# A Mamba-style layer with a mixture-of-experts feed-forward on one core: head and tail of a slot pipeline written out by hand, and one TensorE item moved within the slot

## The chip, the cores and the metric

One core of one Trainium2 chip. The metric is the device time of one execution in microseconds (us); three runs of the kernel before gave 3425.79, 3434.5 and 3435.41 us, median 3434.5 us.

## What is computed

For x of (4, 512, 512), in float32:

```
x1  = x  + layernorm(mamba(layernorm(x)))
out = x1 + layernorm(moe(layernorm(x1)))
mamba: proj = x @ W.T -> gate (8192) | xBC (8192+1024+1024) | dt (128 heads)
       xBC = silu(causal conv over 4 taps);  dt = softplus(dt + dt_bias);  dA = dt * -exp(A_log)
       state-space scan over tokens (128 heads of 64, state 128, 8 groups sharing B and C)
       g = y * silu(gate);  RMS norm over each group of 1024;  g @ out_w.T  (8192 -> 512)
moe:   logits = x @ gate_w.T (8 experts), the best 2, softmax of both;
       base layer x @ base_w.T + b, plus 2 * the weighted rank-16 corrections of the two experts
```

## The kernel before, in words

**Tiling.** The tokens are 4 batches of 512, four tiles of 128 each. The inner width of 8192 is cut in 64 pieces of 128 channels (two heads). A *pair* q (0 to 255) is one piece of one batch: `NPAIR` = 256. Eight pairs make a *unit* u (one group of one batch), 32 units in all. The scan is done in four chunks of 128 tokens: scores within the chunk (`within`, L564), and a product with the state carried from the chunks before (`across`, L575; the states come from `carry`, L588, and VectorE's `advance`, L969 and L974).

**Slots.** All five engines run one Python loop, `for k in SLOTS`, where `SLOTS` is -20 to 270. Slot k holds the steps that pair k, its neighbours and the side work have there, each engine in an order of its own, kept apart by semaphores. TensorE's order in slot k is: `project("x", k+2)`, `within(k)`, `turn(k+1)`, then a *third item* if the slot has one, `output(k-1)`, `across(k)`, at a unit's first slot the sum of squares, `project("g", k+2)`, `carry(k+1)`. Third items are the projections for B and C of the next unit (in slots 3 and 4 of each unit, `extra_of`, 62 of them from unit 1 on), and one-at-a-time steps of the side work, given to free slots by `open_slot`: for the next batch turning the input (`pt`), the dt product (`pd`) and the sums of decays (`pr`, `pc`, `pq`), and for the finished batch the steps of the feed-forward (`ft`, `fr`, `fl`, `ff`). A projection is 12 matmuls of 128x128 by 512 columns (L539), `output` is 12 as well (L605).

**Banks.** `project` and the side work write two PSUM banks in turn, `pA[n % 2]` by the item's number n. `bank_free(n)` waits until item n-2 has been read: for x, B and C that is the third VectorE step of the convolution (`conved`, L951), which follows ScalarE's first tap (L754). ScalarE's `silu` of the convolved tile follows. `turn(k+1)` waits for the state of pair k (`state_ok`, L974), `output(k-1)` for the high and low half of the gated product (`hi` on ScalarE, L834; `lo` on POOL, L1304).

**First batch.** Weights arrive as float32 and are split in a high and a low part (ScalarE L812 and L821, POOL L1270, VectorE L941), used, and stored to scratch for the three later batches. So ScalarE and POOL have more to do there. `raw` and `base` are the landing places of the unsplit weights.

**Head.** In slots -20 to -1 the steps of batch 0 stand one a slot: four tiles are normalised, turned and multiplied by the dt weights one after another, B and C of unit 0 projected at slots -12 and -11, then the softplus (`soft_1`, `soft_2`, `soft_3`, 11 steps on VectorE, two on ScalarE), `pr`, `pc`, `pq`, the store of the decays to scratch and their loads spread over partitions (`load_cum`). TensorE, ScalarE and VectorE first wait for all four parameter loads (`par_in`, 64).

**Tail.** Slots 256 to 270 hold the last output and sum of squares, the last `accumulate` (L1034, one for each of four banks `pO`), and the feed-forward of the last batch, its steps one slot apart.

Of the kernel before, what the change touches and what calls it, by code (L numbers as in the profile page):

```python
# [11 lines left out]
P = 128  # L12
# [26 lines left out]
SOFT = 11  # L39


def layer(nc, a, dr, out):

    with ExitStack() as ctx:
# [53 lines left out]
        e = sb("e", [P, SEQ])  # L98
        va = sb("va", [P, SEQ])
        vb = sb("vb", [P, SEQ])  # L100
        vm = sb("vm", [P, SEQ])
# [24 lines left out]
        def sems(n, name):  # L126
# [7 lines left out]
        (par_in, ffn_in, ec_in, cum_out, ec_out, consts, item, tapped, tap, conved, silued, gated, turned, xdt_ok,  # L134
# [4 lines left out]
                "par_in ffn_in ec_in cum_out ec_out consts item tapped tap conved silued gated turned xdt_ok "  # L139
# [3 lines left out]
        (i_stat, i_var, i_step, i_rstd, x_norm, x_hi, x_copy, x_lo, z_ok, soft, soft_e, soft_ln, a_exp, dt_ok, dl_ok,  # L143
         cum_ok, neg_ok, cumT_ok, ecT_ok) = (
            sem(n) for n in (
                "i_stat i_var i_step i_rstd x_norm x_hi x_copy x_lo z_ok soft soft_e soft_ln a_exp dt_ok dl_ok "
                "cum_ok neg_ok cumT_ok ecT_ok").split())
        (f_stat, f_var, f_step, f_rstd, f_scaled, x1_ok, f_norm, f_xT, rout_ok, f_top, gap_ok, f_idx, idx_ok, ex_ok,
         f_w, low_ok, lowT_ok, fo_ok, fo_scaled, f_done) = (
            sem(n) for n in (  # L150
                "f_stat f_var f_step f_rstd f_scaled x1_ok f_norm f_xT rout_ok f_top gap_ok f_idx idx_ok ex_ok "
                "f_w low_ok lowT_ok fo_ok fo_scaled f_done").split())
# [4 lines left out]
        SLOTS = range(-20, NPAIR + 15)  # L157
# [4 lines left out]
        def b_slot(u):  # L162
            return XC * (u - 1) + 3 if u > 0 else -12

        def c_slot(u):
            return XC * (u - 1) + 4 if u > 0 else -11

        extra = {}
        for u in range(UNITS):
            extra[b_slot(u)] = ("b", u)  # L170
            extra[c_slot(u)] = ("c", u)
# [6 lines left out]
        BS = GROUPS * XC  # L178
        used = set(extra)

        def open_slot(k):
            while 0 <= k < NPAIR and k in used:
                k += 1
            used.add(k)
            return k
# [10 lines left out]
        for b in range(BATCH):  # L196
            last = b == BATCH - 1
            start = NPAIR + 2 if last else BS * (b + 1) + 3
            for t in range(CH):
                n = CH * b + t  # L200
                k = start + t if last else start + 5 * t
# [4 lines left out]
                k = k + 3 if last else open_slot(k + 3)  # L206
                place(k, n, "ft")
                k = k + 1 if last else open_slot(k + 1)
                place(k, n, "fr")
                place(k + 1, n, "weigh")  # L210
                k = k + 2 if last else open_slot(k + 2)
                place(k, n, "fl")
                k = k + 1 if last else open_slot(k + 1)
                place(k, n, "ff")
                place(k + 1, n, "f_out")
        for b in range(BATCH):
            for t in range(CH):
                n = CH * b + t
                k = -16 + t if b == 0 else open_slot(BS * (b - 1) + 34 + 4 * t)
# [4 lines left out]
                k = k + 1 if b == 0 else open_slot(k + 1)  # L224
# [4 lines left out]
            k = k + 4 if b == 0 else open_slot(k + 4)  # L229
            place(k, b, "pr")  # L230
            k = k + 1 if b == 0 else open_slot(k + 1)
            place(k, b, "pc")
            k = k + 1 if b == 0 else open_slot(k + 1)
            place(k, b, "pq")
            place(k + 1, b, "store_cum")
            assert k + 1 < (-2 if b == 0 else BS * b - 3), (k, b)


        item_at, conv_at, w_at = {}, {}, {}
        for k in SLOTS:  # L240
            if is_pair(k + 2):
                item_at["x", k + 2] = len(item_at)
                conv_at["x", k + 2] = len(conv_at)
                w_at["x", k + 2] = len(w_at)
            if extra_of(k):
                item_at[extra_of(k)] = len(item_at)
                conv_at[extra_of(k)] = len(conv_at)
                w_at[extra_of(k)] = len(w_at)
            for step in ("pd", "pt", "pr", "pc", "pq", "ff", "fl", "fr", "ft"):
                if k in at[step]:  # L250
                    item_at[step, at[step][k]] = len(item_at)
            if is_pair(k + 2):
                item_at["g", k + 2] = len(item_at)
                w_at["g", k + 2] = len(w_at)
# [13 lines left out]
        for k in SLOTS:  # L268
            for which, step in ((2, "ff"), (1, "add_1"), (0, "f_stats")):
                if k in at[step]:  # L270
                    f_at["stats", which, at[step][k]] = len(f_at) + 1

# [18 lines left out]
        brought = {k: [] for k in SLOTS}  # L291
# [1138 lines left out]
```

## Time and profile before

| what | value |
|---|---|
| median of three runs | 3434.5 us |
| the profiled execution | 3443.3 us |
| its span, first to last instruction | 3441.4 us |
| TensorE busy (matmuls) | 3300.6 us, 96% |
| ScalarE, VectorE, POOL busy | 76%, 70%, 53% |
| granted TensorE clock, mean share of full speed | 0.985 |
| loads, stores | 202 GB/s mean |

The profile names engines PE (TensorE), PEld (its weight loads), ACT (ScalarE), DVE (VectorE), POOL (GpSimd), SPq (the queue that issues DMAs). "Idle before" and an arrow name what ended the engine's wait. Matmuls overlap, so of a projection of "3.01 us" the next one can start 2.85 us later.

### The profile page before, as it was taken

The numbers are of one execution on the slowest core, as the hardware profiler recorded it, in microseconds if no ns is written. First come the engines' busy times: TensorE is split into PE (matmuls) and PEld (weight loads), VectorE is DVE, ScalarE is ACT, GpSimd is POOL, SyncE is SP. The second block draws the span as 40 slices with busy tenths as digits, with TensorE's granted clock in tenths as the row PEclk, the third lists the DMA queues.
The fourth block names the chain that finished last, engine by engine and source line by source line (L and its number), as shares of the span: only waits on it lengthen the run. The fifth ranks groups of instructions, "written<-read, shape, count | busy, mean of one in ns | idle before, by whom it ended". The sixth has DMA issues, their size and how long they took to land. (4 is left out here: it accounts for less than half of the span.)

```text
span 3441.4 us, 58494 instructions
## 1 busy us (share of the span) xinstructions
PE 3300.6 (96%) x19408; PEld 2696.3 (78%) x19408; DVE 2416.5 (70%) x4143; ACT 2616.7 (76%) x5071; POOL 1822.2 (53%) x1612
## 2 busy tenths in 40 slices
PE   5999999989999999999999999999999999999995
PEld 3787888877887787887888777887888878788883
DVE  4677677777677776767667777668667777666664
ACT  3999988879877777777877776777777777777781
POOL 1677777767555444544444444545444544444443
PEclk8999999999999999999999999999999999999997
DMA  3777777767655555555665555565556555565651
GB/s 148 261 270 265 244 262 260 266 228 256 239 196 183 181 193 202 188 192 177 202 203 199 180 189 184 203 205 190 188 192 203 188 189 184 178 199 197 200 175 36
DMA packets 240168, 696.33 MB, mean 202 GB/s; under 512 B 29952, under 2 KB 67072, under 8 KB 239744
## 3 DMA queue, kind: packets, MB, share of 16 engines
q1 hardware_dynamic: 239872, 692.60, 59.2%
q8 instruction: 160, 2.62, 0.3%
q14 instruction: 136, 1.11, 0.1%
HBM read 577.13 MB, written 115.34 MB: 201 GB/s over the span
## 5 line engine op out<-in xcount | busy, mean ns | idle before, releaser
L539 PE MATMUL pA<-xT,Wc 128*128 128x512 f32 x6912 | 1742.0, 401 | 14.3 <-DVE conv L951 10.2
L539 PEld LDWEIGHTS pA<-xT,Wc 128*128 128x128 f32 x6912 | 1262.1, 189 | 268.7 <-issue 13.0
L605 PE MATMUL pO<-Wo,gT 128*128 128x512 f32 x3072 | 784.8, 404 | 12.8 <-issue 12.5
L951 DVE SCALAR_TENSOR_TENSOR conv<-pA,par,conv 128x511 f32<-128x511 f32 (+2 forms) x960 | 716.2, 746 | 59.8 <-ACT conv L754 37.0
L605 PEld LDWEIGHTS pO<-Wo,gT 128*128 128x128 f32 x3072 | 571.5, 191 | 144.6 <-issue 24.7
L1295 POOL TENSOR_TENSOR y<-y,yi 128x384 f32<-128x384 f32 x256 | 266.8, 1042 | 716.2 <-DVE yi L1017 716.1
L795 ACT ACTIVATE S<-S,tok 128x128 f32<-128x128 f32 x2048 | 627.8, 389 | 8.3
L1280 POOL TENSOR_TENSOR xw<-xdt,tok 128x384 f32<-128x384 f32 x256 | 215.5, 842 | 523.1 <-DVE xdt L999 523.1
L986 DVE TENSOR_TENSOR S<-S,Gm 128x1024 f32<-128x1024 f32 x256 | 473.1, 1848 | 0.0
L779 ACT ACTIVATE sgate<-pA 128x512 f32<-128x512 f32 x256 | 151.5, 592 | 416.8 <-POOL y L1300 409.5
L1304 POOL TENSOR_TENSOR gT<-y,gT 128x512 fp32r<-128x512 f32 x256 | 382.6, 1495 | 107.6 <-ACT gT L834 100.9
L1017 DVE TENSOR_TENSOR yi<-pW,EC 128x384 f32<-128x384 f32 x256 | 142.4, 556 | 368.0 <-PE pW L575 318.5
L1300 POOL TENSOR_TENSOR y<-y,sgate 128x512 f32<-128x512 f32 x256 | 334.3, 1306 | 37.3 <-POOL y L1295 0.9
L772 ACT ACT_TABLE_LOAD x257 | 329.7, 1283 | 4.7
L801 ACT ACT_TABLE_LOAD x255 | 327.2, 1283 | 4.6
L1313 POOL TENSOR_TENSOR ssq<-ssq,sq 128x512 f32<-128x512 f32 x224 | 320.6, 1431 | 0.1
L564 PEld LDWEIGHTS pY<-S,xdt 128*64 128x64 f32 x4096 | 219.1, 136 | 112.3 <-issue 69.1
L1007 DVE SCALAR_TENSOR_TENSOR y<-hsT,par,pY 128x512 f32<-128x512 f32 x256 | 190.7, 745 | 161.0 <-PE pY L564 161.0
L564 PE MATMUL pY<-S,xdt 128*64 128x128 f32 x4096 | 280.1, 279 | 21.4 <-DVE Gm L960 21.4
L802 ACT ACTIVATE S<-S 128x1024 f32<-128x1024 f32 x256 | 267.3, 1044 | 0.0
L974 DVE SCALAR_TENSOR_TENSOR prev<-prev,cdec,pW 128x64 f32<-128x64 f32 x1024 | 242.1, 278 | 18.1
L754 ACT ACTIVATE conv<-pA,par 128x512 f32<-128x512 f32 x320 | 243.8, 762 | 13.2 <-PE pA L539 11.1
(141 smaller groups left out, 3446.1 us busy)
## 6 DMA issues: line engine op xcount, KB each, us to landing
Wc<-scratch_wc SPq DMA_DIRECT2D x432, 512.0 KB, 5.8
S<-scratch_cum SPq DMA_DIRECT2D x256, 512.0 KB, 4.3
Wo<-scratch_wo SPq DMA_DIRECT2D x192, 512.0 KB, 4.1
scratch_wc<-Wc SPq DMA_DIRECT2D x144, 512.0 KB, 6.3
EC<-scratch_ec SPq DMA_DIRECT2D x512, 96.0 KB, 2.9
scratch_wo<-Wo SPq DMA_DIRECT2D x64, 512.0 KB, 4.5
raw<-in_wc SPq DMA_DIRECT2D x73, 256.0 KB, 3.7
base<-in_wc SPq DMA_DIRECT2D x71, 256.0 KB, 3.8
```

What stands on the lines that cost most here:

```text
L539: mm = pe.matmul(pA[n % 2][:, :], Wc[:, w % NW, wl, k, :], xT[:, (u // GROUPS) % 2, xl, k, :], start=(m == 0), stop=(m == 3 * KT - 1))
L564: mm = pe.matmul(pY[h * HD:(h + 1) * HD, c * P:(c + 1) * P], xdt[:, q % 2, c * P + h * HD:c * P + (h + 1) * HD], S[:, q % 3, h, c, :], sta ...
L605: mm = pe.matmul(pO[c][:, :], gT[:, gl, c * P:(c + 1) * P], Wo[:, q % NO, wl, :], start=(p == 0 and m == 0), stop=(p == XC - 1 and m == 2))
L772: act.activation(dst, conv[:, t % 2, :], ACT.Silu).then_inc(silued, 1)
L795: last = act.activation(S[:, q % 3, h, c, :], S[:, q % 3, h, c, :], ACT.Relu, bias=tok[:, b % 2, g, NEG, j:j + 1])
L801: act.activation(cdec[:, q % 4, :, :], cdec[:, q % 4, :, :], ACT.Exp, scale=-1.0).then_inc(cdec_ok, 1)
L802: act.activation(S[:, q % 3, :, :, :].rearrange("p h c i -> p (h c i)"), S[:, q % 3, :, :, :].rearrange("p h c i -> p (h c i)"), ACT.Exp, ...
L951: ins = dve.scalar_tensor_tensor(out=conv[:, t % 2, s:], in0=pA[n % 2][:, 0:SEQ - s], scalar=tap_of(kind, q, TAPS - 1 - s), in1=conv[:, t ...
L986: dve.tensor_tensor(S[:, q % 3, :, :, :].rearrange("p h c i -> p h (c i)"), S[:, q % 3, :, :, :].rearrange("p h c i -> p h (c i)"), Gm[:, ...
L1300: pool.tensor_tensor(y[:, q % 2, :], y[:, q % 2, :], sgate[:, q % 2, :], ALU.mult).then_inc(g_ok, 1)
L1304: pool.tensor_tensor(gT[:, 1, :], y[:, q % 2, :], gT[:, 0, :].bitcast(F32), ALU.subtract).then_inc(g_lo, 1)
L1313: pool.tensor_tensor(ssq[:, :], ssq[:, :], sq[:, :], ALU.add).then_inc(ss_sum, 1)
```

## The change

1. **Slots.** `SLOTS` is 0 to 256. What stood in slots -20 to -1 and 257 to 270 is written out on each engine, with an order of its own. The feed-forward steps of the last batch and the input steps of batch 0 are not placed in slots.
2. **Head.** Each of the parameter loads has its own semaphore, and nothing waits for all of them at the start. The copies `xnT` of batch 0 are made by ScalarE ahead of its high parts; side items get banks of their own (`bank_of`) out of `pO`, `pW`, `pY`; B, C and x of unit 0 are projected between the dt products and `pc`.
3. **Softplus, in every batch.** 9 counted steps on VectorE in place of 11; the addition of the mask behind the logarithm goes to POOL (`add_ln`, at the end of `gate` and `sum_squares` in the slot of `soft_3`), and `soft_3` waits for it. Its tiles lie in the x tiles of the batch.
4. **Every slot.** On TensorE the third item stands behind `across(k)`.
5. **Last slots and tail.** From slot 254 on `across(k)` stands ahead of `output(k-1)`; the last two sums of squares go to VectorE; the last unit's `accumulate` waits bank by bank (`o_last`); `output(255)` stands behind the sum of squares; the feed-forward of the last four tiles is in hand order, with its base product split off (`expert_base`) and banks of its own; the last addition is VectorE's.

```diff
-        SLOTS = range(-20, NPAIR + 15)
+        SLOTS = range(NPAIR + 1)
...
                 for k in SLOTS:                      # TensorE
                     u, p = divmod(k, XC)
-                    if is_pair(k + 2):
+                    if k > 0 and is_pair(k + 2):
                         project("x", k + 2)
                     if is_pair(k):
                         within(k)
                     if is_pair(k + 1):
                         turn(k + 1)
+                    if k >= NPAIR - 2 and is_pair(k):
+                        across(k)
+                    if k == NPAIR:
+                        sum_squares(u - 1)
+                    if is_pair(k - 1):
+                        output(k - 1)
+                    if k < NPAIR - 2:
+                        across(k)
                     if extra_of(k):
                         project(*extra_of(k))
...
-                    if is_pair(k - 1):
-                        output(k - 1)
-                    if is_pair(k):
-                        across(k)
```

TensorE's written-out head and tail (the other engines have theirs):

```diff
                 pe.wait_ge(consts, 5)
-                pe.wait_ge(par_in, 64)
+                turn_x(0)
+                turn_x(1)
+                pe.wait_ge(wdt_in, 16)
+                dt_product(0)
+                turn_x(2)
+                dt_product(1)
+                turn_x(3)
+                dt_product(2)
+                dt_product(3)
+                project("b", 0)
+                project("c", 0)
+                project("x", 0)
+                sum_decay("pc", 0)
+                sum_decay("pr", 0)
+                turn_cum(0)
+                project("g", 0)
+                project("x", 1)
...
+                score(0)
+                project("g", 1)
...
+                turn(0)
+                turn_b(0)
+                project("x", 2)
+                carry(0)
...
+                turn_f(LAST)
...
+                route(LAST)
+                turn_f(LAST + 1)
...
+                route(LAST + 1)
+                expert_base(LAST)
+                turn_f(LAST + 2)
+                route(LAST + 2)
+                turn_low(LAST)
+                expert_low(LAST)
...
```

Softplus on VectorE, and POOL's new step:

```diff
                 def soft_2(b):
...
-                    dve.tensor_scalar(va[:, :], e[:, :], 1.0, None, ALU.add).then_inc(soft, 1)
+                    dve.tensor_scalar(va, e, 1.0, None, ALU.add).then_inc(soft, 1)
...
-                    dve.tensor_scalar(vb[:, :], va[:, :], -1.0, None, ALU.add).then_inc(soft, 1)
-                    dve.tensor_scalar(vm[:, :], vb[:, :], 0.0, None, ALU.is_equal).then_inc(soft, 1)
-                    dve.tensor_add(vb[:, :], vb[:, :], vm[:, :]).then_inc(soft, 1)
-                    dve.reciprocal(vb[:, :], vb[:, :]).then_inc(soft, 1)
+                    dve.tensor_scalar(vm, va, 1.0, None, ALU.is_equal).then_inc(soft, 1)
+                    dve.scalar_tensor_tensor(out=vb, in0=va, scalar=-1.0, in1=vm, op0=ALU.add, op1=ALU.add
+                                             ).then_inc(soft, 1)
+                    dve.reciprocal(vb, vb).then_inc(soft, 1)
+                    dve.tensor_mul(vb, vb, e).then_inc(soft, 1)
...
                 def soft_3(b):
-                    dve.wait_ge(soft_ln, b + 1)
-                    dve.tensor_add(va[:, :], va[:, :], vm[:, :]).then_inc(soft, 1)
+                    dve.wait_ge(soft_m, b + 1)
...
+                def add_ln(b):
+                    _, va, _, vm = soft_tiles(b)
+                    pool.wait_ge(soft_ln, b + 1)
+                    pool.tensor_tensor(va, va, vm, ALU.add).then_inc(soft_m, 1)
```

## Rows read from the trace of the kernel before

**Rows 1.** The page: TensorE's busy tenths in 40 slices of the span
```profile
PE   5999999989999999999999999999999999999995
```

**Rows 2.** What TensorE waited for, whole run: us in total, times, longest
```profile
PE pW L550 <- DVE prev L974: 30.4, 25, 4.9
...
PE pA L659 <- DVE vm L1109: 15.2, 1, 15.2
...
PE pA L539 <- DVE conv L951: 10.2, 10, 3.9
```

**Rows 3.** Timeline, 0 to 64 us: start, us, engine, line, operation, idle before and releaser
```profile
10.18 0.69 DVE L1040 BATCH_NORM_STATS2 i_stats<-acc 128x6 f32<-128x512 f32 x1 [9.18 <-DMA par<-in_params]
...
12.72 1.09 PE L642 MATMUL pA<-ident,acc 128*128 128x128 f32 x4 [12.72 <-DVE acc L1048]
...
15.22 2.08 PE L650 MATMUL pA<-wdt,xnT 128*128 128x128 f32 x8 [1.41 <-DVE xnT L1057]
...
28.84 4.36 PE L539 MATMUL pA<-xT,Wc 128*128 128x512 f32 x12 [2.01 <-DVE xT L1058]
...
44.17 0.68 DVE L1073 SCALAR_TENSOR_TENSOR e<-z 128x512 f32<-128x512 f32 x1
...
49.00 3.35 DVE L1089 RECIPROCAL vb<-vb 128x512 f32<-128x512 f32 x1
...
62.05 0.69 DVE L1126 COPY vb<-pA 128x512 f32<-128x512 f32 x1 [0.61 <-PE pA L667]
```

**Rows 4.** The loads of x (tile acc, 0 to 12 us), issue to landing
```profile
DMA to landing us min/median/max: 2.7/3.4/4.2
```

**Rows 5.** ScalarE's timeline, 64 to 125 us
```profile
98.90 0.60 ACT L779 ACTIVATE sgate<-pA 128x512 f32<-128x512 f32 x1 [1.38 <-PE pA L539]
...
110.89 0.60 ACT L779 ACTIVATE sgate<-pA 128x512 f32<-128x512 f32 x1 [0.51 <-POOL y L1300]
```

**Rows 6.** The page's costliest groups: the ScalarE and VectorE steps of a slot
```profile
L951 DVE SCALAR_TENSOR_TENSOR conv<-pA,par,conv 128x511 f32<-128x511 f32 (+2 forms) x960 | 716.2, 746 | 59.8 <-ACT conv L754 37.0
...
L795 ACT ACTIVATE S<-S,tok 128x128 f32<-128x128 f32 x2048 | 627.8, 389 | 8.3
...
L801 ACT ACT_TABLE_LOAD x255 | 327.2, 1283 | 4.6
...
L754 ACT ACTIVATE conv<-pA,par 128x512 f32<-128x512 f32 x320 | 243.8, 762 | 13.2 <-PE pA L539 11.1
```

**Rows 7.** TensorE's timeline in a slot with a third item, third batch
```profile
1370.27 3.01 PE L539 MATMUL pA<-xT,Wc 128*128 128x512 f32 x12
1373.12 2.96 PE L605 MATMUL pO<-Wo,gT 128*128 128x512 f32 x12
...
1376.49 3.02 PE L539 MATMUL pA<-xT,Wc 128*128 128x512 f32 x12
...
1379.93 2.33 PE L539 MATMUL pA<-xT,Wc 128*128 128x512 f32 x9
```

**Rows 8.** POOL's timeline after such a slot in the first batch
```profile
250.57 1.61 POOL L1304 TENSOR_TENSOR gT<-y,gT 128x512 fp32r<-128x512 f32 x1 [0.71 <-ACT gT L834]
```

**Rows 9.** TensorE's timeline at the same place
```profile
252.53 3.02 PE L605 MATMUL pO<-Wo,gT 128*128 128x512 f32 x12
```

**Rows 10.** VectorE's timeline in the softplus of the third batch
```profile
1571.21 1.65 DVE L1098 TENSOR_TENSOR va<-va,e 128x512 f32<-128x512 f32 x1
...
1576.03 0.69 DVE L1109 TENSOR_TENSOR vm<-tok,a_b 128x512 f32<-128x512 f32 x1
```

**Rows 11.** TensorE's timeline after it
```profile
1578.08 0.63 PE L550 MATMUL pW<-ident,hsT 128*128 128x128 f32 x4 [2.29 <-DVE prev L974]
```

**Rows 12.** Timeline of all engines, 3345 to 3442 us
```profile
3379.57 5.46 PE L605 MATMUL pO<-Wo,gT 128*128 128x512 f32 x12 [5.68 <-issue]
...
3387.77 2.73 DVE L1034 SCALAR_TENSOR_TENSOR acc<-pO,rv,acc 128x512 f32<-128x512 f32 x4 [1.46 <-POOL rv L1290]
...
3396.07 1.11 PE L675 MATMUL pA<-ident,acc 128*128 128x128 f32 x4 [9.97 <-DVE acc L1138]
```

More of the change, by code:

```diff
@@ L133, in layer @@
         x_in, fx_in, f_out = sems(CH, "x_in"), sems(CH, "fx_in"), sems(CH, "f_out")
-        (par_in, ffn_in, ec_in, cum_out, ec_out, consts, item, tapped, tap, conved, silued, gated, turned, xdt_ok,
+        (par_in, wdt_in, bias_in, a_in, ffn_in, ec_in, cum_out, ec_out, consts, item, tapped, tap, conved, silued, gated, turned, xdt_ok,
          xw_ok, states, carried, state_ok, cdec_ok, lagged, exped, s_ok, intra, inter, yi_ok, y_ok, y_sum, g_ok,
@@ L138, in layer @@
             sem(n) for n in (
-                "par_in ffn_in ec_in cum_out ec_out consts item tapped tap conved silued gated turned xdt_ok "
+                "par_in wdt_in bias_in a_in ffn_in ec_in cum_out ec_out consts item tapped tap conved silued gated turned xdt_ok "
                 "xw_ok states carried state_ok cdec_ok lagged exped s_ok intra inter yi_ok y_ok y_sum g_ok "
@@ L194, in place @@
                 at[step][k] = n
-        for b in range(BATCH):
-            last = b == BATCH - 1
-            start = NPAIR + 2 if last else BS * (b + 1) + 3
+        for b in range(BATCH - 1):
             for t in range(CH):
                 n = CH * b + t
-                k = start + t if last else start + 5 * t
+                k = BS * (b + 1) + 3 + 5 * t
                 place(k - 3, n, "f_load")
@@ L239, in layer, with add_item @@
-        item_at, conv_at, w_at = {}, {}, {}
+            assert k + 1 < BS * b - 3, (k, b)
+        item_at, bank_of, behind, conv_at, w_at = {}, {}, {}, {}, {}
+        ring, latest = [pA[0], pA[1]], []
+        def add_item(key, bank=None):
+            if bank is None:
+                bank = ring[0]
+                ring.reverse()
+            n = len(item_at)
+            item_at[key] = n
+            bank_of[n] = bank
+            behind[n] = next((m for m, other in reversed(latest) if other is bank), None)
+            latest.append((n, bank))
+            if key[0] in ("x", "b", "c"):
+                conv_at[key] = len(conv_at)
+            if key[0] in ("x", "b", "c", "g"):
+                w_at[key] = len(w_at)
@@ L493, in _ @@
                         store_out(at["f_out"][k])
+                    if NPAIR - 8 <= k < NPAIR - 4:
+                        load_fx(LAST + k - (NPAIR - 8))
+                for t in range(CH - 1):
+                    store_out(LAST + t)
+                sp.wait_ge(f_last, 1)
+                sp.dma_start(out[(TILES - 1) * P:TILES * P, :], x_tile(TILES - 1)).then_inc(f_out[CH - 1], 16)
                 for t in range(CH):
@@ L593, in output @@
                     u, p = divmod(q, XC)
+                    if q == 0:
+                        pe.wait_ge(dl_ok, 1)
+                        pe.wait_ge(gated, 1)
+                        pe.wait_ge(conved, conv_at["x", 1] + 1)
                     pe.wait_ge(g_hi, q + 1)
```

469 lines of the change are left out of this document (335 added, 134 removed).

## Prediction

> **What bounds the kernel now.** I read the page's 40 slices first: TensorE is at nine tenths or more in 37 of them, at eight in one, and at half in the first and the last [rows 1]. So there are two places to win, the ends, and one to lose, the loop, where TensorE's own work is the clock. The list of TensorE's waits [rows 2] says how little the loop has to give: 30.4 us behind the state (L974) in 25 waits, 10.2 us for a bank (L951) in 10. The timelines of both ends then show chains in which every engine waits in turn. The profiled execution took 3443.3 us, 1.9 more than its span and 8.8 more than the median; I work out a difference on its rows and take it from the median, 3434.5. A measurement of this kernel can tell about 0.3% (10 us) from no change.
>
> **Head, start.** VectorE begins at 10.18 us, because it waits for all parameters [rows 3], though the loads of x, issued from 0.8 us on, need 2.7 to 4.2 us [rows 4]. With a semaphore each it can begin near 4: 6 us.
>
> **Head, four tiles.** Turn, copy, dt product go round one tile at a time: first turn 12.72, dt product 15.22 after 1.41 us of waiting for VectorE's copy [rows 3]. In the new order turns and products interleave, so TensorE is the bound: 4 x 1.09 + 4 x 2.08 us from 6.6, with 0.5 lost before the third step: the last dt product ends at about 19.5. Before it stood behind B's projection (28.84 + 4.36) and ended at 34. That is 15 us.
>
> **Head, softplus.** It starts at 44.17, behind C's projection and convolution, and TensorE waits 15.2 us for it (L1109) [rows 2, 3]. After: dt is complete at 20; absolute value 0.7, exponential 0.6, the two remaining low parts beside it, then on VectorE 0.43 + 0.43 + 0.69 + 3.35 (the reciprocal) + 0.69 and 3 x 0.69: ready at 30 (3.35 and 0.69 from [rows 3]; 0.43 is my estimate for a step with one operand, from the 0.69 of one with two). TensorE meanwhile projects B, C and x from 22 on: 4.36 us for the first, as for B before, 2.9 for each further one once it is warm [rows 3, 7], so it comes to `pc` at 32. Two sums, a copy, the turn and a copy more end at 35.5 where the same copy ended at 62.7 [rows 3]: 27 us earlier.
>
> **Head, until the loop runs.** From there ScalarE is the chain: all its head steps stand in one line. After the copy of B (about 47) come decays of pair 0 and 1 (8 x 0.31 and two small ones, 1.28 of table, 1.25, then the same without a table), the weight splits, the silu of gate 1, decays and tap of pair 2, with four more table loads [rows 6]. I add 23 us: the silu of gate 2 falls at 70, where it stood at 98.90 [rows 5]: 29 us earlier. But TensorE then has x of slot 1 at 68, so ScalarE is 2.4 us late against it; before it was level. In the first batch a slot takes ScalarE as long as TensorE (98.90 to 110.89 for ScalarE with 0.5 us idle [rows 5]; a plain TensorE slot is 11.25), so some of that is paid in waits. **-27 us**; ends -31 (all of the 29, and a warmer TensorE) and -20 (TensorE at half clock through B, C, x and the sums, as the 4.36 of B against 2.9 in the loop shows: 1.5 us on each of five).
>
> **Tail, to the last accumulate.** `output(255)` starts at 3379.57 after 5.68 us idle, takes 5.46 us where 3.02 is normal, and the accumulates run from 3387.77 to 3390.50 [rows 12, 9]. After, `across(255)` no longer stands behind `output(254)`: I get it at 3367.5 in place of 3373.1. `yi`, sum, gate, high and low part follow (0.6 + 1.0 + 1.3 + 0.6 + 1.3, and gaps): low part ready 3373.4. The sum of squares, 1.3 us, goes first, hidden of its own root; output runs 3374.7 to 3379 at a clock between the two; accumulates follow bank by bank, the last ends near 3379.8: **-10.7 us**, ends -12 and -7.
>
> **Tail, the feed-forward.** From the end of the accumulates to the first turn it was 5.57 us [rows 12]. The new order puts the moments of tile 13 and 14 and the whole `add_1(13)` ahead of `norm_f(12)`: 2.3 us more. TensorE then needs some 37 us for its four tiles as before (its base product moves into gaps, but turn 14 stands behind it). The last addition on VectorE takes 0.7 for POOL's 1.3, yet POOL's addition of tile 14 is released just when the last scaling is: an operation of VectorE beside POOL's took 1.65 us where alone it takes 0.69 [rows 10], +1. Together **+2 us**, ends -2 and +4. The Trainium skill, page "SBUF — State Buffer", section "SBUF: two separate sides", has this as an exclusive lock: the later one waits out the whole operation of the other. By that the last scaling would wait all of POOL's 1.3 us and the sum would be 0.3 us higher.
>
> **Loop, softplus.** Before, its third part starts right behind `inherit` and is stretched by POOL, step after step (1.65 in place of 0.69), until 1576.72 [rows 10]; TensorE waits 2.29 us for the state behind it [rows 11]. After, VectorE stands still until POOL has summed, gated, added squares and then added the logarithm's mask: 1.0 + 1.3 + 1.3 + 1.3 from 1569.1, so 1574.3; its four steps of 0.43 to 0.69 and one collision end at 1578, 1.4 us later than before. Queued behind it are `advance`, and TensorE's turn. The second part has the same number of steps, one heavier (+0.3). In the first batch POOL has three weight splits more behind it: +2.3. Sum 2.6 + 1.7 + 1.7 = 6, and 1 for a clock that falls after such waits: **+7 us**; ends -3 (if only the shorter count matters, 1 us each) and +10.
>
> **Loop, the moved item.** 62 of them are B and C. Their bank is needed by the next x projection. Before, output (2.85), `across` (0.6), g and `carry` (3.44) lay between: 3.4 us of spare. After, from the item's start to the next x there are 2.85 + 3.44 = 6.29 us [rows 7]; what must fit is 3.01 for the item, 0.76 for the tap, 3 overlapping steps of 0.75 that take 2.31, and 0.2 of handing over: 6.3 [rows 6, 7]. It fits to a hair. I take 0.05 each, **+3 us**, ends 0 and +15 (0.25 each). The other third items are read in 0.3 to 2 us or by an engine that comes later anyway: nothing. Next, output in such a slot loses its cover: it must find the low part. In the first batch POOL ended it at 252.18 for an output at 252.53 [rows 8, 9], and ScalarE will now be 0.4 us later after each, as its tap waits for the item: 0.2 to 0.4 in two places of 7 units, **+3 us**, ends 0 and +7. Against that, `across` and what hangs on it come up to 2.85 us earlier; where VectorE is late in feed-forward slots the state waits shrink [rows 2], **-3 us**, ends -5 and 0. SP's queue and POOL's are not moved past anything in the loop; EC loads, released by `yi`, come earlier there.
>
> **Sum.** -27 - 10.7 + 2 + 7 + 3 + 3 - 3 = -25.7: 3434.5 - 26 = 3408.5 us.
>
> **Rivals.** (1) *The loop costs nothing*: the bank fits and softplus keeps its stalls. Then -36: 3398. For it: the waits of today are few; against: the POOL chain ahead of `soft_3` is plain in the order. (2) *ScalarE keeps the first batch*: it enters 2.4 us late and stays the bound, and each item in slots 3 and 4 adds to it; half the head's gain is waited off: -26 + 14 = -12, 3422. For it: 0.5 us idle in a slot of 12 [rows 5]; against: later batches have room, and a late engine's loss is paid once. (3) *Slower: the bank.* TensorE stops in front of the next x on `conved` of B or C. If tap or convolution come 0.6 us later than I have them, it is 62 x 0.6 = 37 us, with a lower clock after some of the waits some more: 37 - 29 = +8, 3443. It decides from 29 / 62 = 0.47 us a wait. For it: no spare left, and bank waits of up to 3.9 us exist [rows 2]; against: ScalarE and VectorE stand idle when the item ends in the later batches. (4) That the item isn't moved in effect, since TensorE would wait for the low part first, costs what I counted as +3 and no more.
>
> **Chances.** Forecast 0.58 (3400 to 3419), rival 1 0.20, rival 2 0.14, rival 3 0.08. Faster by over 0.3%: the first two and half of rival 2, 0.85; within 0.3%: the other half and a little, 0.08; slower 0.07. The range goes from 3390 (rival 1 with a few us more at the ends) to 3427 (rival 2 with its bounds).
>
> **What would show it.** Right: VectorE starts near 4 us, the copy of the turned sums ends near 36, the silu of gate 2 near 70; last accumulate some 51 us before the end of the span, `output(255)` after under 2.5 us of idling. State waits of 3 to 4 us at the three softplus places. Bank waits (L951) for TensorE in some tens, under 0.1 us each in the later batches. Wrong: the head's copy later than 42; bank waits of 0.3 us and more in every unit; state waits at softplus gone; a tail from the accumulates on shorter than 48 us.

## The result, and the profile after

The changed kernel takes 3406.97 us, median of four runs (3405.38 to 3408.66), against 3434.95 for the kernel before beside it (3425.79 to 3435.56): ratio 0.9925, 95% interval 0.9907 to 0.9942. That is 28.0 us less; the prediction said 26 less, in a range of 3390 to 3427. The number came out near, but the terms under it did not all, and the largest finding is in the loop: the change lost 6 us there, and two small edits, to the order on POOL and to the place of B and C, bring the kernel to 3370.6 us (`early_bc`, below).

The page of the changed kernel, execution of 3408.7 us; slices as in [rows 1]:

```profile
span 3405.8 us, 58507 instructions
...
PE   7999999989999999999999999999999999999996
```

TensorE's half-idle slices at both ends are now seven and six tenths: the ends are shorter, the middle is as full as before.

TensorE's waits over the whole run (us in total, times, longest), to be held against [rows 2]:

```profile
PE pW L596 <- DVE prev L1148: 34.6, 15, 7.0
PE pY L610 <- DVE Gm L1134: 17.7, 24, 2.1
...
PE pA L585 <- DVE xT L1238: 3.4, 1, 3.4
PE pW L669 <- DVE ssq L1386: 3.3, 1, 3.3
```

The state (L974, now L1148) is waited for fewer times and longer, 7.0 us at worst; of the 15.2 us for the softplus in the head 1.3 are left.

The head, timeline from 2 to 68 us, TensorE, VectorE and ScalarE (start, length):

```profile
3.64 0.69 DVE L1217 BATCH_NORM_STATS2 i_stats<-acc 128x6 f32<-128x512 f32 x1 [2.64 <-DMA acc<-in_x]
...
13.90 1.11 PE L703 MATMUL pY<-wdt,S 128*128 128x128 f32 x8
18.43 7.33 PE L585 MATMUL pA<-xT,Wc 128*128 128x512 f32 x24 [3.42 <-DVE xT L1238]
25.60 2.88 PE L585 MATMUL pO<-xT,Wc 128*128 128x512 f32 x12
29.79 1.13 PE L713 MATMUL pY<-acc,mask 128*128 128x512 f32 x2 [1.31 <-DVE acc L1282]
...
32.40 0.69 DVE L1306 COPY acc<-pW 128x512 f32<-128x512 f32 x1 [0.15 <-PE pW L722]
...
43.59 0.60 ACT L941 ACTIVATE Bt<-pY 128x512 f32<-128x512 f32 x1
...
65.77 0.58 ACT L892 ACTIVATE sgate<-pA 128x512 f32<-128x512 f32 x1
```

VectorE starts at 3.64 (10.18 before), the copy of the turned sums ends at 33.1 (62.7), ScalarE's silu of gate 2 starts at 65.77 (98.90 [rows 5]). From the copy of B, 43.59, ScalarE needs 22.2 us.

I cut both executions at the same four instructions; "again" is a second execution of the kernel before, the first experiment:

```
                                        before   again   after   after - before, - again
span's start to x projection of slot 1    99.3    94.5    65.5      -33.8   -29.0
from there to slot 254's product         3257.7  3257.6  3264.0      +6.3    +6.4
from there to the last accumulate's end    33.5    32.9    26.4       -7.1    -6.5
from there to the span's end               50.9    52.1    50.0       -0.9    -2.1
sum                                      3441.4  3437.0  3405.8      -35.6   -31.2
```

### The profile page after: what moved, and what is told of

Read it like the earlier page. It is cut to its first block, busy times and chain, and to the rows that moved or that the text cites. A ratio compares the mean times of both kernels' runs of the same rounds, so it can differ in the third digit from the quotient of the medians.

```text
span 3405.8 us, 58507 instructions
## 1 busy us (share of the span) xinstructions
PE 3301.8 (97%) x19408; PEld 2699.7 (79%) x19408; DVE 2359.1 (69%) x4134; ACT 2624.0 (77%) x5073; POOL 1828.7 (54%) x1613
## 3 DMA queue, kind: packets, MB, share of 16 engines
q14 instruction: 136, 1.11, 0.1%
## 4 chain that ended last, share of the span: by engine, by line
PE 85%; DVE 9%; issue 3%; ACT 2%; POOL 1%; DVEq 0%; DMA 0%; POOLq 0%; ACTq 0%
PE pA L585 39%; PE pO L655 20%; PE pY L610 7%; PE pW L621 5%; PE pW L634 4%; PE pW L596 4%; DVE S L1160 2%; PE pA L756 1%; DVE prev L1148 1%; DVE conv L1125 1%; PE pW L669 1%; ACT S L908 1%; DVE wf L1362 1%; DVE Gm L1134 0%; PE pO L756 0%
## 5 line engine op out<-in xcount | busy, mean ns | idle before, releaser
L585 PE MATMUL pA<-xT,Wc 128*128 128x512 f32 x6876 | 1711.5, 399 | 4.7 <-DVE xT L1238 3.4
L1125 DVE SCALAR_TENSOR_TENSOR conv<-pA,par,conv 128x511 f32<-128x511 f32 x954 | 711.6, 746 | 221.2 <-ACT conv L867 198.6
L1553 POOL TENSOR_TENSOR gT<-y,gT 128x512 fp32r<-128x512 f32 x256 | 391.6, 1530 | 224.3 <-ACT gT L947 220.9
L1160 DVE TENSOR_TENSOR S<-S,Gm 128x1024 f32<-128x1024 f32 x256 | 437.1, 1707 | 5.4 <-ACT S L915 5.4
L1562 POOL TENSOR_TENSOR ssq<-ssq,sq 128x512 f32<-128x512 f32 x222 | 309.4, 1394 | 59.0 <-ACT sq L959 59.0
L610 PEld LDWEIGHTS pY<-S,xdt 128*64 128x64 f32 x4096 | 219.8, 137 | 112.3 <-issue 62.0
L610 PE MATMUL pY<-S,xdt 128*64 128x128 f32 x4096 | 281.0, 279 | 21.6 <-DVE Gm L1134 17.7
L1143 DVE COPY prev<-pW 128x128 f32<-128x128 f32 x256 | 73.7, 288 | 266.2 <-PE pW L634 266.2
L1148 DVE SCALAR_TENSOR_TENSOR prev<-prev,cdec,pW 128x64 f32<-128x64 f32 x1024 | 242.0, 278 | 18.1
```

Source lines behind the costliest of these rows:

```text
L585: mm = pe.matmul(bank_of[n][:, :], Wc[:, w % NW, wl, k, :], xT[:, (u // GROUPS) % 2, xl, k, :], start=(m == 0), stop=(m == 3 * KT - 1))
L610: mm = pe.matmul(pY[h * HD:(h + 1) * HD, c * P:(c + 1) * P], xdt[:, q % 2, c * P + h * HD:c * P + (h + 1) * HD], S[:, q % 3, h, c, :], sta ...
L1125: ins = dve.scalar_tensor_tensor(out=conv[:, t % 2, s:], in0=bank_of[n][:, 0:SEQ - s], scalar=tap_of(kind, q, TAPS - 1 - s), in1=conv[:, t ...
L1148: ins = dve.scalar_tensor_tensor(out=prev[:, c, cols], in0=prev[:, c - 1, cols], scalar=cdec[:, q % 4, h, c - 1:c], in1=pW[:, c * P + h * ...
L1160: dve.tensor_tensor(S[:, q % 3, :, :, :].rearrange("p h c i -> p h (c i)"), S[:, q % 3, :, :, :].rearrange("p h c i -> p h (c i)"), Gm[:, ...
L1553: pool.tensor_tensor(gT[:, 1, :], y[:, q % 2, :], gT[:, 0, :].bitcast(F32), ALU.subtract).then_inc(g_lo, 1)
```

## The experiments

**A second look at the kernel before** (no edit), since its traced execution was 8.8 us above its median.

> The kernel before, unchanged, for a second trace. Its profiled execution took 3443.3 us, 8.8 above its own median, while the changed kernel's profiled execution was 1.7 above its. Theory: those 8 us are chance in that one execution and sit in the loop; a second trace should have a span of 3431 to 3436 and from the x projection of slot 1 to the first product within the chunks of slot 254 some 3250 us (3257.7 in the first trace), while the head stays at 99.3 and the last 84.4 us stay. Rival: tracing always costs the kernel before about 8 us; then the span is 3440 or more again.

Measured: 3438.95 us, span 3437.0. The theory fell: the loop took the same time in both traces (3257.7 and 3257.6 us), and the head 94.5 in place of 99.3. A projection of 12 products takes 3.0 us at full clock. In the head of the first trace four took 4.36, 4.58, 5.46 and 5.25 us; in the second the same four took 3.02, 2.98, 3.01 and 3.80, while a pair that had taken 5.74 took 8.59. Together that is 4.0 of the 4.8 us, and the mean granted clock of the two heads was 0.79 and 0.84. So the head of the kernel before takes 94 to 99 us, mostly by what clock TensorE gets, and the change saves 29 to 34 us of it.

The kernel before ran again beside each group of experiments, with medians of 3436.8, 3436.5 and 3438.0 us, where it had 3434.95 beside the changed kernel. So between medians of different groups a difference of about 3 us is not told from none; there the stretches within the traces decide.

**The moved item alone, and taken back.** `only_item` is the kernel before with the whole block of third items behind `across(k)`; `item_back` is the changed kernel with the whole block ahead again; `bc_back` moves only B and C ahead:

```diff
 # bc_back, TensorE
+                    if extra_of(k):
+                        project(*extra_of(k))
...
                     if is_pair(k - 1):
                         output(k - 1)
                     if k < NPAIR - 2:
                         across(k)
-                    if extra_of(k):
-                        project(*extra_of(k))
                     if k in at["pd"]:
...
```

> The kernel before with the third item moved behind the product across chunks, and nothing else. Theory: B and C slots get 0.10 us longer, 62 of them, +6 us, and first-batch outputs wait for the low part, +2; the feed-forward and scaling slots give back about 4 us; sum +4 us, between 0 and +8. A slot with B or C reads 14.14 us in place of 14.04. Rival (the item costs nothing, the changed kernel's longer loop is softplus alone): -4 to 0 us and slots of 14.04.

> The changed kernel with all third items ahead of output and the product across chunks again in slots below 254. Theory: the mirror image of moving it in the kernel before: -4 us against the changed kernel's 3407, so 3403, between 3399 and 3407. Rival (softplus alone makes the loop longer): 3407 to 3411.

> The changed kernel with only the projections for B and C ahead of output again; the other third items stay behind the product across chunks. Theory: it takes the 62 x 0.10 = 6 us and the waits for the low part back and keeps what the feed-forward slots gained: 3399 us, between 3396 and 3403, below the version with all items back. Rival (the side items' place gives nothing): the same as with all items back, within 1 us.

Measured: `only_item` 3444.99 us, ratio to before 1.0023 (1.0014 to 1.0033), 8.2 us slower; `item_back` 3402.2, ratio 0.9899 (0.9885 to 0.9914); `bc_back` 3396.1, ratio 0.9876 (0.9856 to 0.9895). All three signs are as the theory had them: the moved item costs; `only_item` costs just more than its range of 0 to 8 allowed. Where it costs is seen by the time from one unit to the next at the product within the chunks, in us:

```
slots                         before  only_item  item_back  bc_back   after
 48-56  (softplus 1)          114.36    117.58     115.75   119.09   120.21
112-120 (softplus 2)          106.86    108.39     109.67   110.79   109.99
176-184 (softplus 3)          105.64    107.02     108.65   110.82   110.03
all other slots, 1 to 254    2927.90   2928.49    2922.51  2915.05  2920.80
```

Three things stand in it. B and C behind `across` cost 5.8 us in the other slots (2920.80 less 2915.05), the +6 that the prediction had for the bank and the first batch. The side items behind `across` give 7.5 us there (2922.51 less 2915.05), more than twice the -3 predicted, and lose 6.6 again in the three softplus units (340.70 less 334.07). And `bc_back` is 10.9 us faster than the changed kernel by medians but 5.3 in the loop: its four executions lie 10 us apart, its traced head was 2.2 us shorter (the clock rose earlier there: the second dt product took 1.06 us for 1.91), and 2.7 us of its feed-forward are two products of the tail at full clock (below).

How the bank hides its 0.1 us: timeline of a slot with B, TensorE, changed kernel (B and g stand in one row, as nothing idles between them) and, behind it, `item_back`, with all items ahead.

```profile
1334.50 3.01 PE L585 MATMUL pA<-xT,Wc 128*128 128x512 f32 x12
...
1342.32 5.73 PE L585 MATMUL pA<-xT,Wc 128*128 128x512 f32 x24
1347.89 0.83 PE L634 MATMUL pW<-xw,Bt 128*128 128x128 f32 x6
1348.64 3.00 PE L585 MATMUL pA<-xT,Wc 128*128 128x512 f32 x12
```

```profile
1339.57 3.02 PE L585 MATMUL pA<-xT,Wc 128*128 128x512 f32 x12
1342.43 0.83 PE L634 MATMUL pW<-xw,Bt 128*128 128x128 f32 x6
1343.01 3.01 PE L585 MATMUL pA<-xT,Wc 128*128 128x512 f32 x12
```

The next x starts 0.75 us behind the start of `carry` where it was 0.58; VectorE's third step for the bank of B ends at 1348.50, 0.14 us ahead of it. No idle time is shown at that row, as TensorE's rows overlap: the slot, from x to x, is 14.14 us, where it is 14.04 in `item_back` and in the kernel before. The view of waits has only 1.0 us in 3 for this bank. A wait this short is read from starts, not from waits.

**The logarithm's mask.** `vec_add` takes it to VectorE again (POOL's calls of `add_ln` go), `early_ln` leaves it on POOL but ahead of sum, gate and squares, `early_bc` is `early_ln` with B and C ahead of output too:

```diff
 # early_ln, POOL
+                    if k in at["soft_3"]:
+                        add_ln(at["soft_3"][k])
                     if is_pair(k):
                         sum_y(k)
                         gate(k)
...
-                    if k in at["soft_3"]:
-                        add_ln(at["soft_3"][k])
```

```diff
 # vec_add, VectorE, soft_3
-                    dve.wait_ge(soft_m, b + 1)
+                    dve.wait_ge(soft_ln, b + 1)
                     dve.wait_ge(soft, at + 6)
+                    dve.tensor_add(va, va, vm).then_inc(soft_m, 1)
+                    dve.wait_ge(soft_m, b + 1)
```

> The changed kernel with the logarithm's mask added by VectorE inside the third part of the softplus again; POOL has no part in it. Theory (VectorE stands still behind POOL's sum, gate, squares and addition, 5.1 us in the trace, and TensorE's turn pays): the units with a softplus, slots 48 to 56, 112 to 120 and 176 to 184, fall from 120.2, 110.0 and 110.0 us to about 117, 107 and 107; TensorE's waits for the state at the three places fall from 23.3 us to about 15; in all -8 us, 3399 us, between 3396 and 3403. Rival (the softplus places are long because the moved item and the clock meet there): 3405 to 3408, units unchanged.

> The changed kernel with POOL's addition of the logarithm's mask ahead of its sum and gate of the slot, not behind its squares. Theory: VectorE gets on some 3 us earlier and its steps then stand beside POOL's sum and gate, stretched as before; the waits at the three places fall to about 14 us and the time by 8 us, to 3399, between 3396 and 3404. Rival: the 1.3 us that sum, gate and low part come later reach TensorE's output, and nothing is gained: 3405 to 3409.

> The early addition on POOL and the projections for B and C ahead of output, in one kernel. Theory: both gains are of different slots and add up: 3396 - 8 = 3388 us, between 3385 and 3393, the fastest so far. With B and C ahead of output alone the softplus units were 119.1, 110.8 and 110.8 us; here about 115, 107 and 107. Rival: in the softplus slots the two share one cover, and only half of the second gain is left: 3392 to 3394.

Measured: `vec_add` 3397.3 us, ratio 0.9887 (0.9868 to 0.9906); `early_ln` 3386.2, ratio 0.9853 (0.9837 to 0.9869); `early_bc` 3370.6, ratio 0.9809 (0.9793 to 0.9825). The three softplus units, 340.2 us in the changed kernel, take 327.9, 321.2 and 319.3. The direction was right each time, but `early_ln` gave 20.7 us in place of 8, and with it `early_bc` 36.4 in place of 19; both lie outside their ranges. The changed kernel at the second softplus, timeline of VectorE, POOL and TensorE:

```profile
1537.64 1.02 POOL L1544 TENSOR_TENSOR y<-y,yi 128x384 f32<-128x384 f32 x1 [3.22 <-DVE yi L1191]
1538.80 1.28 POOL L1549 TENSOR_TENSOR y<-y,sgate 128x512 f32<-128x512 f32 x1
...
1540.05 1.29 POOL L1562 TENSOR_TENSOR ssq<-ssq,sq 128x512 f32<-128x512 f32 x1
...
1541.29 1.29 POOL L1574 TENSOR_TENSOR acc<-acc 128x512 f32<-128x512 f32 x1
...
1542.62 1.75 DVE L1275 TENSOR_TENSOR acc<-acc 128x512 f32<-128x512 f32 x1 [5.12 <-POOL acc L1574]
...
1547.52 0.63 PE L596 MATMUL pW<-ident,hsT 128*128 128x128 f32 x4 [3.38 <-DVE prev L1148]
1547.90 4.58 PE L655 MATMUL pO<-Wo,gT 128*128 128x512 f32 x12
```

The same place with the addition early:

```profile
1527.27 1.28 POOL L1574 TENSOR_TENSOR acc<-acc 128x512 f32<-128x512 f32 x1
...
1530.29 0.68 DVE L1275 TENSOR_TENSOR acc<-acc 128x512 f32<-128x512 f32 x1
1530.52 1.33 POOL L1544 TENSOR_TENSOR y<-y,yi 128x384 f32<-128x384 f32 x1 [1.96 <-DVE yi L1191]
...
1536.93 0.66 PE L596 MATMUL pW<-ident,hsT 128*128 128x128 f32 x4
```

POOL stood idle for 3.22 us ahead of its sum, and the addition fits into that; it delays nothing. VectorE's wait of 5.12 us is gone, and TensorE's turn waits for nothing. In the three softplus units the waits for the state fell from 23.3 to 11.1 us. That is 12.2 of the 19.0 us; most of the rest is the clock. Stretches of 6 us behind such a wait, the changed kernel (granted clock is the third number from the end):

```profile
1531.00:1537.00 6.00, 5.75 (x24) 4.85 (x25) 4.71 (x8) 5.49 (x7) 0.84 (x1) 0.72 0.64 218
1547.00:1553.00 6.00, 5.49 (x23) 4.58 (x24) 4.91 (x8) 1.92 (x3) 0.84 (x1) 0.72 0.32 119
```

The second place is the one of 1536.93 above; with the addition early:

```profile
1537.00:1543.00 6.00, 6.00 (x32) 5.09 (x33) 4.75 (x7) 5.35 (x8) 1.86 (x2) 1.00 0.72 253
```

The share of 0.72 is a stretch that is partly at 1.2 and partly at 2.4 GHz: the output behind the wait takes 4.58 us in place of 3.02. I added what such projections and outputs take above 3.02 us, between slots 1 and 254: 14.5 us in 9 places for the changed kernel, 9.6 in 6 for `vec_add`, 6.6 in 4 for `early_ln`; in the softplus units alone it fell from 11.3 to 5.1 us by `early_ln`. Such a product costs 1.4 to 2.0 us more than the wait ahead of it shows. Not every wait of over 2 us has one behind it: nine of ten have in the changed kernel, four of seven in `early_ln`.

`early_bc` is nearly 5 us below what the two edits give together (3407.0 - 20.7 - 10.9 = 3375.4); in the loop it is 7.7 us (33.6 saved, where the two save 20.6 and 5.3), 5.2 of them in slots 1 to 32. Its units there take 98.30 us, where `bc_back` has 99.65, with one wait of 1.41 us (L610 for `Gm`) less in each. VectorE's low part (L1115) and POOL's squares (L1562) start together there; first `bc_back`, then `early_bc`, each DVE and POOL:

```profile
224.79 1.88 DVE L1115 SCALAR_TENSOR_TENSOR Wo<-base,par,Wo 128x512 fp32r<-128x512 f32 x1 [2.51 <-ACT Wo L934]
```

```profile
224.84 1.28 POOL L1562 TENSOR_TENSOR ssq<-ssq,sq 128x512 f32<-128x512 f32 x1
```

```profile
223.22 0.75 DVE L1115 SCALAR_TENSOR_TENSOR Wo<-base,par,Wo 128x512 fp32r<-128x512 f32 x1 [2.50 <-ACT Wo L934]
```

```profile
223.28 1.84 POOL L1562 TENSOR_TENSOR ssq<-ssq,sq 128x512 f32<-128x512 f32 x1
```

In one kernel VectorE's operation is 1.1 us longer and POOL's is normal, in the other it is the reverse, from starts that lie 0.05 and 0.06 us apart. The Trainium skill, page "SBUF — State Buffer", section "SBUF: two separate sides", has one of two such operations blocked for the whole of the other, the one that starts first having the ports. The trace agrees nearly on the length: one operation grows by 1.13 us beside the other's 1.28, and the other by 0.56 beside 0.75. It doesn't show the order: VectorE's row starts first both times. In the 6 us ahead of this place the rows of the two kernels agree within 0.02 us, so which of the two operations waits decides 1.4 us a unit. What tips it (a few hundredths of a us in when each was released) I can't name, and no edit here was made for it.

**Spreading the softplus.** In `early_bc`, the reciprocal and the product behind it get a slot of their own and the third part comes one slot later:

```diff
-            place(k + 3, b, "soft_3")
-            k = open_slot(k + 4)
+            place(k + 3, b, "soft_r")
+            place(k + 4, b, "soft_3")
+            k = open_slot(k + 5)
...
```

The new step `soft_r` holds the two operations, cut out of `soft_2`.

> The version with the early addition and B and C ahead of output, and in it the reciprocal and the product behind it in a slot of their own, the third part one slot later. Theory: what is left at the three softplus places (a wait of 2.6 to 4.5 us for the state, then a projection of 4.58 us at the lower clock in place of 3.01) comes from VectorE having 7.2 us of softplus in one slot, 3.35 of them the reciprocal; spread over two slots it fits beside the 6.8 us of the slot's own steps, and 3 x (2.6 + 1.6) = 12 us go: 3370.6 - 12 = 3358, between 3353 and 3364. Rival (the waits only move to the new slot, each with its own low clock): 3369 to 3376.

Measured: 3368.9 us, ratio to before 0.9792 (0.9776 to 0.9808); against `early_bc`, by the two ratios, no difference that can be told, and above the 3353 to 3364 expected. The theory holds at its place, with 8 of the 12 us: the three softplus units fell from 110.96, 104.84 and 103.47 to 106.63, 102.33 and 102.31, 8.0 us, and the waits for the state there from 11.2 to 3.5 us, so they did not just move. The total doesn't show it: the units of slots 1 to 32 went from 86.12, 98.30, 98.30 and 98.52 to 87.20, 99.65, 99.62 and 99.87, 5.1 us, with the 1.88 us operation of the collision just shown again in each; head and tail of the traced execution took 2.1 us more. The gain was local, and a phase elsewhere took most of it.

**The head.** `all_pars` lets TensorE and VectorE wait for x and all parameters first; `bcx_late2` projects B, C and x of unit 0 behind the sums (the list of banks follows the order):

```diff
 # all_pars, TensorE (VectorE the same without x)
                 pe.wait_ge(consts, 5)
+                for t in range(CH):
+                    pe.wait_ge(x_in[t], 16)
+                pe.wait_ge(wdt_in, 16)
+                pe.wait_ge(bias_in, 16)
+                pe.wait_ge(a_in, 16)
+                pe.wait_ge(par_in, 16)
                 turn_x(0)
```

```diff
 # bcx_late2
-                project("b", 0)
-                project("c", 0)
-                project("x", 0)
                 sum_decay("pc", 0)
                 sum_decay("pr", 0)
                 turn_cum(0)
+                project("b", 0)
+                project("c", 0)
+                project("x", 0)
```

> The changed kernel with TensorE and VectorE waiting for x and all parameter loads before the first step. Theory: VectorE starts at 10.2 in place of 3.6 us and everything up to the x projection of slot 1 is later by the same 5 to 6.5 us, since the head is one chain: 3412 to 3413 us. Rival (the copies after the dt products and ScalarE's chain set the end of the head, and the start is hidden): under 2 us, 3407 to 3409.

> The changed kernel with B, C and x of unit 0 projected behind the sums and the turned sums in the head, not between the dt products and the sums. Theory (TensorE's 13 us for them were hidden behind the softplus): TensorE idles from 15 to 28 us, the copy of the turned sums ends some 3 us earlier or level (33.09 us before), the copy of B and all of ScalarE's chain behind it come some 10 us later, and x of slot 1 starts near 75 us in place of 65.5: 3417, between 3412 and 3421. Rival (ScalarE's own steps set the end of the head, the projections are hidden either way): 3407 to 3410.

Measured: `all_pars` 3412.7 us, ratio 0.9934 (0.9915 to 0.9954), x of slot 1 at 71.2: 5.7 us later, median 5.7 more. The start is paid in full. `bcx_late2` 3415.5 us, ratio 0.9934 (0.9916 to 0.9952), x of slot 1 at 73.0, 7.5 us later, while the copy of the turned sums ended at 32.2, only 0.9 earlier; the loop behind was the same 3261.4 us from unit to unit. TensorE's wait for the softplus is then 13.18 us in one piece, so the projections were indeed hidden behind it, and ScalarE's chain hangs on them.

**The tail.** `out_first` puts `output(255)` ahead of the last sum of squares, `late_across` puts output ahead of `across(k)` in slots 254 and 255 too:

```diff
 # late_across
-                    if k >= NPAIR - 2 and is_pair(k):
-                        across(k)
...
-                    if k < NPAIR - 2:
+                    if is_pair(k):
                         across(k)
```

```diff
 # out_first
-                    if k == NPAIR:
-                        sum_squares(u - 1)
                     if is_pair(k - 1):
                         output(k - 1)
+                    if k == NPAIR:
+                        sum_squares(u - 1)
```

> The changed kernel with output(255) ahead of the last sum of squares on TensorE. Theory (the root of the sum of squares, 3 us and more behind its product, then ends later than the output and the accumulates wait for it): output starts 2 us earlier, at 3348, the accumulates end 3 to 5 us later: 3411, between 3408 and 3414. Rival (the 3.3 us that TensorE waits for VectorE's second addition of squares are on the path): the end comes 2 us earlier, 3405.

> The changed kernel with output ahead of the product across chunks in slots 254 and 255 too. Theory: the last products across come 3 to 5.6 us later and the chain behind the last with them: from the first product within the chunks of slot 254 to the end of the last accumulate 31 us in place of 26.4, and the time 3411.5, between 3410 and 3414. Rival (VectorE and POOL are the chain there and the order on TensorE is hidden): under 1 us, 3406 to 3408.

Measured: `out_first` 3410.4 us, ratio 0.9917 (0.9899 to 0.9936), accumulates 29.7 us behind slot 254's product in place of 26.4. The stretch is as the theory had it; the totals, 3.4 us apart by medians and the other way by ratios, do not tell. `late_across` 3408.35 us, ratio 0.9913 (0.9895 to 0.9931): its accumulates end 32.3 us behind, 5.8 later, a little more than the theory's 4.6, but the time is only 1.4 us more, below its range of 3410 to 3414. TensorE in the changed kernel's tail:

```profile
3341.42 0.94 PE L621 MATMUL pW<-CT,prev 128*128 128x128 f32 x6 [0.38 <-DVE prev L1148]
3342.11 3.02 PE L655 MATMUL pO<-Wo,gT 128*128 128x512 f32 x12
3348.43 1.87 PE L669 MATMUL pW<-ones,ssq 128*128 128x1 f32 x8 [3.30 <-DVE ssq L1386]
3350.16 4.90 PE L655 MATMUL pO<-Wo,gT 128*128 128x512 f32 x12
...
3363.35 1.12 PE L730 MATMUL pA<-ident,acc 128*128 128x128 f32 x4 [8.29 <-DVE acc L1318]
...
3371.24 5.34 PE L756 MATMUL pO<-base,xnT 128*128 128x512 f32 x8
```

and in that of `late_across`:

```profile
3346.61 1.10 PE L621 MATMUL pW<-CT,prev 128*128 128x128 f32 x6
3353.76 1.87 PE L669 MATMUL pW<-ones,ssq 128*128 128x1 f32 x8 [6.05 <-DVE ssq L1384]
3355.49 5.46 PE L655 MATMUL pO<-Wo,gT 128*128 128x512 f32 x12
...
3376.14 3.60 PE L756 MATMUL pO<-base,xnT 128*128 128x512 f32 x8
```

The last product across chunks is 5.2 us later, the accumulates 5.8, and 2.8 us of that come back in the feed-forward: its second routing product took 1.17 us in place of 2.15, and its first base product 3.60 in place of 5.34, as both also did in `bc_back`. The first turns behind the accumulates are at or near 1.2 GHz (granted clock 0.50 in the changed kernel, 0.54 in `late_across`); in some executions the clock rises one product sooner. The traced executions are 3.1 us apart; the 1.4 us between the medians is within what separate groups differ by.

## Why the prediction was right, and where its steps were off

The forecast was the likeliest case and its sum 2 us from the median. That it is so near is in part luck. Measured on the trace from which they were worked out, the terms come to -35.6 us, where they were -25.7: head, feed-forward and loop all came out better by 3 to 7 us, and only the tail worse. But that trace stood 8.8 us above the median of its kernel, and the changed kernel's only 1.7 above its own; against the second trace the difference is -31.2 us, and between the medians -28.0. So the errors of the terms were met by an execution that happened to be slow, more than by each other.

- **Head, predicted -27 us.** Measured -33.8 against the trace it was worked out from, outside its own ends, and -29.0 against the second. The start (6 us) was worth 5.7 in `all_pars`, and ScalarE's chain 22.2 us for the 23 predicted. The step that was mis-sized is the four tiles: I had the products of dt at 2.08 us each and the last one ending at 19.5; the third and fourth took 1.06 and 1.11 us, about half, as at the higher clock level, and the last ended at 15.0. B's projection started at 18.43 for the 22 predicted, the copy of the sums ended at 33.1 for 35.5. The end for "a warmer TensorE", -31, was too near. The term also held back some 4 us for ScalarE, which was to enter the loop 2.4 us late: x of slot 1, put at 68, came at 65.46, and gate 2 at 65.77, 0.3 behind it. Slots 1 to 48 took 592.7 us, where the kernel before took 593.8 and 595.3, so no such payment is seen.
- **Tail to the last accumulate, predicted -10.7 us.** Measured -7.1. Its `across(255)` came 12.0 us behind slot 254's product where I had 10.5 (2.68 us of waiting for `xdt` ahead of `across(254)`, and an output at 3.77 us behind it); and the sum of squares, which I called hidden, held TensorE for 3.30 us, with the output behind it at 4.90 for the 4.3 that I took. `out_first` shows that its place ahead of the output is still the better one, by 3.3 us.
- **Feed-forward of the tail, predicted +2 us.** Measured -0.9, inside its ends (-2.1 against the second trace, just outside them). The collision that I placed at the last scaling is there: 1.47 us for 0.51, beside POOL's addition of 1.26, so 0.96 us more for the 1 predicted, and not the whole 1.26.

```profile
3399.55 0.51 DVE L1318 TENSOR_SCALAR acc<-acc,f_mv,f_rs 128x512 f32<-128x512 f32 x1
3400.77 1.47 DVE L1318 TENSOR_SCALAR acc<-acc,f_mv,f_rs 128x512 f32<-128x512 f32 x1 [0.71 <-POOL f_rs L1582]
3402.28 0.69 DVE L1512 TENSOR_TENSOR acc<-acc,raw 128x512 f32<-128x512 f32 x1
```

- **Loop, softplus, predicted +7 us.** The mechanism is shown: the waits at the three places went from 18.1 to 23.3 us, 3.4 to 7.0 at the third part (3 to 4 was named as the sign; the first batch has the 7.0), and go with the order on POOL. With the items ahead, the units cost 7.2 us more than before, the number predicted. With the items behind, as in the change, they cost 13.4 more, and `vec_add` gives 12.3 back. The term that was too small is the 1 us put down for the clock: in these units the slow products together took 11.3 us above 3.02 each, where they took 4.8 before.
- **Loop, moved item, predicted +3 us (3 bank, 3 low part, -3 feed-forward slots).** Measured +4.5 by `item_back` in the loop, +6.7 by `only_item`. B and C are +5.3 for the +6 (5.8 in the other slots, -0.5 in the softplus units), the side items -0.8 for the -3, made of two large parts, -7.5 and +6.6, of which I had only seen the first, and at less than half. The second is at the softplus places, a lower clock behind waits of the same length (23.3 us against 23.7 in `item_back`, with 11.3 and 6.4 us above 3.02 in the products behind them). I hadn't seen that the two edits of the loop meet.
- **Loop in sum, predicted +10 us, measured +6.3**: the above is +11.7 (7.2 + 4.5), and 5.4 us of gain in other slots, `item_back` against before, were in no term; 3.7 of them are bank and state waits in the first batch that the kernel before had in both traces and `item_back` has not. What in the change removed them wasn't tried.
- **Rivals.** The loop does cost, 6.3 us, so the first fell. The second, that ScalarE keeps the first batch, fell too: slots 1 to 48 are no longer than before (above); TensorE's waits between 100 and 600 us are 6.9 us in 5 for `Gm` (6.4 in 5 before, between 170 and 690 us) and 0.8 us in 3 for the low part. The slower case fell: bank waits are 1.0 us in 3. Its mechanism is there (the slot is 0.1 us longer with nothing idle) and a fifth of what it needed (0.47 us).

Left open: why the same wait of 2.2 to 2.6 us is followed by the lower clock in one kernel and not in another. In slot 144 the changed kernel and `early_ln` both wait 2.17 us, and the output behind it takes 4.59 us in the first and 3.02 in the second; in slot 80, with the same wait in both, it is `early_ln` that has the 4.58. The changed kernel, `all_pars`, `bcx_late2`, `out_first` and `late_across` have one loop, and all five had 110.0 us in both later softplus units, so it isn't chance there; in slots 208 to 216 the kernel before had 109.82 us in one execution and 108.21 in the other. The Trainium skill, page "TensorE: Matmul & The Clock Gate", section "What's actually happening", calls the number of slow products at a start variable between runs of the same kernel; the two heads of the kernel before, 99.3 and 94.5 us, agree with that.

## What to carry to other kernels

When a step moves to another engine, place it where that engine waits anyway: one addition, moved ahead of three steps of POOL that couldn't start yet, was worth 20.7 us, over four times the 4.7 us of the moved items. Price a wait of TensorE by what runs behind it as well: 2 to 7 us of waiting often put about 1.5 us on the next product, and two edits that each look cheap can meet at the same wait. Work out a difference on more than one trace of the kernel before, as a single execution can stand 9 us from its median. Measure a gain of a few us at its own slots too, since a collision elsewhere can hide or double it.

## What the runs showed that I had not expected

A collision of VectorE and POOL that falls the other way by a few hundredths of a us moves each of the first four units by 1.2 to 1.4 us: 98.30 in `early_bc`, 99.65 in `spread` and `bc_back`; the fifth and sixth units don't differ. And one execution differs from another of the same kernel by 5 us in the head alone, mostly by the clock at its projections.

The fastest version, by the median, is `spread` at 3368.9 us, level with `early_bc` at 3370.6: 1.1% under the changed kernel, 2% under the one before.
